# The second layer norm's scaling on the vector engine, and weight fetches and projections at other places of the plan

### What does this kernel compute?

```python
x = x + _L1_ffn_ref(_layernorm(x), ...)      # "moe"
x = x + _L1_attn_b_ref(_layernorm(x), ...)   # "rms"
x = x + _L1_ffn_ref(_layernorm(x), ...)      # "moe"

def _L1_ffn_ref(src, ...):
    ...                                       # 16 heads of 8, full softmax
    x = _layer_norm(src + attn, ln1_g, ln1_b)
    keys = (x @ router_w + router_b)[..., 0]
    expert_idx = jnp.remainder(jnp.floor(keys).astype(jnp.int32), 4)
    for e in range(4):
        h = jax.nn.relu(x @ W1[e] + b1[e])    # 128 -> 512
        y = h @ W2[e] + b2[e]                 # 512 -> 128
        ff_out = ff_out + jnp.where((expert_idx == e)[..., None], y, 0.0)
    return _layer_norm(x + ff_out, ln2_g, ln2_b)
```

### What was edited?

Everything lies in stream, but for one thing in the program: buffers of the feed-forward layers are given back after the last of them. Of the expert batches, DVE now does the k = 1 scaling always, and for the last batch the k = 0 scaling too; the reciprocal square root stays on POOL. There are six weight buffers instead of four, and three hidden ones instead of four; the first six weight fetches have rows of their own, four of them ahead of the scatter; the second expert product comes three units later. Projections take every second row. The router's mask and its triangle of ones are bf16.

```diff
-NWB = 4
+NWB, NHB = 6, 3
 ...
-            yield 18 + k, ("xT", n, k)
-            yield 22 + k, ("q", n, k)
-            yield 25 + k, ("k", n, k)
-            yield 28 + k, ("v", n, k)
+            yield 18 + 2 * k, ("xT", n, k)
+            yield 22 + 2 * k, ("q", n, k)
+            yield 26 + 2 * k, ("k", n, k)
+            yield 30 + 2 * k, ("v", n, k)
 ...
         for j in range(ET):
-            yield 54 if j < NWB else 85 + 8 * ((j - NWB) // 2), ("weights", n, j)
+            yield (37, 40, 43, 46, 63, 67)[j] if j < NWB else 88 + 8 * ((j - NWB) // 2), ("weights", n, j)
 ...
         for i in range(ET // 2 + 1):
-            yield min(83 + 8 * i, 120), ("w2", n, i)
-        yield 123, ("ystore", n)
-        yield 127, ("gather", n)
+            yield min(86 + 8 * i, 119), ("w2", n, i)
+        yield 121, ("ystore", n)
+        yield 126, ("gather", n)
 ...
-    mask = sb("mask", [P, NE, TPB + 1])
+    mask = sb("mask", [P, NE, TPB + 1], BF16)
+    counts = sb("triangle_and_ones", [P, 2, P], BF16)
 ...
+    def on_vector(n, k):
+        return n == NB - 1 or k == 1
+
+    def normalise(e, n, k, chain):
+        x = x1_of(n)
 ...
+        for t in range(TPB):
+            chain(e.tensor_scalar(x[:, t, :], x[:, t, :], mv2[:, k, t, 0:1], rs2[:, k, t:t + 1], ALU.subtract, ALU.mult))
+        chain.sync()
+        done(e.tensor_tensor(x, x, tiled(G2 if k else G1), ALU.mult))
+        done(e.tensor_tensor(x, x, tiled(B2 if k else B1), ALU.add))
+        if k == 0:
+            done(e.tensor_tensor(weighed, x, tiled(RW), ALU.mult))
+        else:
+            xb = c.x[:, n % B * TPB:(n % B + 1) * TPB, :]
+            done(e.tensor_tensor(xb, xb, x, ALU.add))
 ...
-                e.matmul(out, earlier, mask[:, :, :], start=True, stop=False, skip_group_check=True)
+                e.matmul(out, counts[:, 0, :], mask[:, :, :], start=True, stop=False, skip_group_check=True)
 ...
     def vector(e):
 ...
+            elif kind == "scale":
+                k = key[2]
+                if on_vector(n, k):
+                    chain = Chain(e, s_px if k else s_pc)
+                    chain.at(C_X * nth(n) + 2 if k else C_RW * nth(n) + C_OB + 2)
+                    chain.sync()
+                    normalise(e, n, k, chain)
 ...
     def gpsimd(e):
 ...
             done(e.tensor_scalar(rs2[:, k, :], mv2[:, k, :, 1], 1e-5, None, ALU.add))
             done(e.tensor_tensor(rs2[:, k, :], rs2[:, k, :], c.neghalf[:, :], ALU.pow))
-            for t in range(TPB):
 ...
+            if not on_vector(n, k):
+                normalise(e, n, k, chain)
```

More of the change, by code:

```diff
@@ L869, in before @@
         for k in range(2):
-            yield 18 + k, ("xT", n, k)
-            yield 22 + k, ("q", n, k)
-            yield 25 + k, ("k", n, k)
-            yield 28 + k, ("v", n, k)
+            yield 18 + 2 * k, ("xT", n, k)
+            yield 22 + 2 * k, ("q", n, k)
+            yield 26 + 2 * k, ("k", n, k)
+            yield 30 + 2 * k, ("v", n, k)
         if kind == "rms":
             for k in range(2):
-                yield 31 + k, ("q_sums", n, k)
-                yield 33 + k, ("k_sums", n, k)
-            yield 36, ("rsqrt", n)
+                yield 34 + k, ("q_sums", n, k)
+                yield 36 + k, ("k_sums", n, k)
+            yield 39, ("rsqrt", n)
         for k in range(2 * self.splits(n)):
@@ L955, in stream @@
     rb = wm[:, 4 * P + 2:4 * P + 3]
-    earlier, ones = rt[:, 0:P], rt[:, P:2 * P]
     hundreds = rt[:, 2 * P:2 * P + TPB]
@@ L994, in stream @@
     xs, xsT = sb("slots", [P, ET, D]), sb("slots_T", [P, ET * P])
-    hid = sb("hidden", [P, NWB, NF, P])
+    hid = sb("hidden", [P, NHB, NF, P])
     rk = sb("ranks", [P, NE, TPB + 1])
@@ L1020, in stream @@
     s_wl = [S(f"expert_weights_loaded{i}") for i in range(NWB)]
-    s_pc, s_dv, s_px, s_dw, s_rw = S("moe_pool_steps"), S("moe_vector_steps"), S("moe_pool_last_steps"), S("moe_vector_last_steps"), S("weight_rows_ready")
+    s_pc, s_dv, s_px, s_dw, s_rw = S("moe_token_steps"), S("moe_vector_steps"), S("moe_token_last_steps"), S("moe_vector_last_steps"), S("weight_rows_ready")
     s_var = [S(f"moe_variances_ready{k}") for k in range(2)]
-    NSET = 6
+    NSET = 7
     nth = lambda n: plan.count("moe", n)
@@ L1043, in tiled, with done @@
         return rows[:, row:row + 1, :].to_broadcast([P, TPB, D])
+    def on_vector(n, k):
+        return n == NB - 1 or k == 1
+    def normalise(e, n, k, chain):
+        x = x1_of(n)
+        def done(ins):
+            chain(ins)
+            chain.sync()
[9 more added lines that the diff above has]
+            done(e.tensor_tensor(xb, xb, x, ALU.add))
     def tensor(e):
@@ L1162, in tensor @@
                 out = c.ps[:, mbank(key), 0:NE * (TPB + 1)].rearrange("p (x t) -> p x t", x=NE)
-                e.matmul(out, earlier, mask[:, :, :], start=True, stop=False, skip_group_check=True)
+                e.matmul(out, counts[:, 0, :], mask[:, :, :], start=True, stop=False, skip_group_check=True)
                 for t in range(TPB):
-                    ins = e.matmul(out[:, :, t + 1:TPB + 1], ones, mask[:, :, t:t + 1].to_broadcast([P, NE, TPB - t]), start=False, stop=(t == TPB - 1), skip_group_check=True)
+                    ins = e.matmul(out[:, :, t + 1:TPB + 1], counts[:, 1, :], mask[:, :, t:t + 1].to_broadcast([P, NE, TPB - t]), start=False, stop=(t == TPB - 1), skip_group_check=True)
                 ins.then_inc(s_mf, 1)
@@ L1188, in tensor @@
                     for f in range(NF):
-                        ins = e.matmul(c.ps[:, mbank(key), (j % 2) * P:(j % 2 + 1) * P], hid[:, j % NWB, f, :], wb[:, j % NWB, NF * P + f * D:NF * P + (f + 1) * D], start=(f == 0), stop=(f == NF - 1))
+                        ins = e.matmul(c.ps[:, mbank(key), (j % 2) * P:(j % 2 + 1) * P], hid[:, j % NHB, f, :], wb[:, j % NWB, NF * P + f * D:NF * P + (f + 1) * D], start=(f == 0), stop=(f == NF - 1))
                 ins.then_inc(s_mf, 1)
@@ L1252, in scalar @@
             elif kind == "h":
-                if k >= NWB:
-                    e.wait_ge(s_mf, M.done(("w2", n, (k - NWB) // 2)))
+                if k >= NHB:
+                    e.wait_ge(s_mf, M.done(("w2", n, (k - NHB) // 2)))
                 for f in range(NF):
-                    ins = e.activation(hid[:, k % NWB, f, :], src[:, f * P:(f + 1) * P], ACT.Relu, bias=wb[:, k % NWB, EB1 + f:EB1 + f + 1])
+                    ins = e.activation(hid[:, k % NHB, f, :], src[:, f * P:(f + 1) * P], ACT.Relu, bias=wb[:, k % NWB, EB1 + f:EB1 + f + 1])
                 ins.then_inc(s_ed, 1)
@@ L1264, in vector @@
         e.memset(mask[:, :, :], 0.0).then_inc(s_set, 1)
+        e.tensor_copy(counts[:, :, :].rearrange("p a n -> p (a n)"), rt[:, 0:2 * P]).then_inc(s_set, 1)
         e.memset(xs[:, :, :], 0.0).then_inc(s_set, 1)
@@ L1462, in scale @@
             done(e.tensor_tensor(rs2[:, k, :], rs2[:, k, :], c.neghalf[:, :], ALU.pow))
-            for t in range(TPB):
[L1464 to L1475, removed]
+            if not on_vector(n, k):
+                normalise(e, n, k, chain)
+                assert chain.n == (C_X if k else C_RW)
         e.memset(v[:, :, :, :, HD:HD + 1], 1.0).then_inc(s_set, 1)
@@ L3083 @@
 LAYERS = ("alibi", "ffn0", "delta", "ffn1", "mamba", "stream")
+LAST_FFN = "ffn1"
 def program(nc, ins, out):
@@ L3094, in program @@
         s_wf = core.kept_sem("integer_weights_converted")
-        wint = core.sb("wint", [P, 9 * P], I32)
-        wffn = core.sb("wffn", [P, 9 * P], F32)
+        ffn_ctx = ExitStack()
+        wint = core.sb("wint", [P, 9 * P], I32, ffn_ctx)
+        wffn = core.sb("wffn", [P, 9 * P], F32, ffn_ctx)
         wg, wu, wd = wffn[:, 0:3 * P], wffn[:, 3 * P:6 * P], wffn[:, 6 * P:9 * P].rearrange("p (j d) -> p j d", j=3)
@@ L3128, in program @@
             core.end_layer()
+            if layer == LAST_FFN:
+                ffn_ctx.close()
         prev = core.prev
```

### What does the profiler show before the change?

The page is one execution under the profiler, slowest core; times in us unless marked ns, Lnnn a source line. Parts: engine busy times, 40 slices in busy tenths (PEclk is TensorE's granted clock), DMA queues, the critical chain, the costliest instruction groups (busy, mean ns, idle before and its releaser), DMA issues.

```text
span 4911.7 us, 93060 instructions
## 1 busy us (share of the span) xinstructions
PE 4005.2 (82%) x37312; PEld 1676.6 (34%) x37312; DVE 3175.2 (65%) x4623; ACT 2808.2 (57%) x5448; POOL 1173.4 (24%) x1398
## 2 busy tenths in 40 slices
PE   4888867778787677856989898989999999989872
PEld 2334333344343444541223232323222222323232
DVE  4777524445444377618977776767979998777821
ACT  2667623231312255514866677777988987767651
POOL 3221001010100023231233443423121213161424
PEclk7999989888987878857989898989999999989886
DMA  2222001010100000001122212132111111222112
GB/s 78 58 58 58 10 16 23 22 23 1 22 2 0 8 1 1 1 30 40 48 70 59 80 49 80 49 89 46 41 47 22 48 48 36 83 74 71 38 45 91
DMA packets 141119, 204.36 MB, mean 42 GB/s; under 512 B 51906, under 2 KB 88770, under 8 KB 140436
## 3 DMA queue, kind: packets, MB, share of 16 engines
q1 hardware_dynamic: 123924, 137.97, 11.6%
q0 software_dynamic: 16768, 60.49, 4.0%
HBM read 123.34 MB, written 64.68 MB: 38 GB/s over the span
## 4 chain that ended last, share of the span: by engine, by line
PE 57%; DVE 20%; ACT 7%; issue 6%; POOL 4%; DMA 2%; SPq 2%; another core or an unknown queue 2%; POOLq 0%; DVEq 0%; ACTq 0%
PE ps L1095 13%; PE ps L1068 8%; DVE stream_max_pieces L1294 8%; PE ps L1080 5%; PE ps L545 3%; PE ps L1867 3%; PE ps L1181 2%; PE ps L1189 2%; PE ps L504 2%; ACT stream_probs L1207 2%; PE ps L2558 1%; ACT stream_hidden L1256 1%; DVE mamba_conv_sum L2853 1%; PE ps L255 1%
## 5 line engine op out<-in xcount | busy, mean ns | idle before, releaser
L1294 DVE TENSOR_REDUCE stream_max_pieces<-ps 128x2 f32<-128x1024 f32 x1536 | 1797.0, 1217 | 438.2 <-PE ps L1080 361.7
L1207 ACT ACTIVATE stream_probs<-ps 128x512 f32<-128x512 f32 x3072 | 1654.7, 600 | 493.8 <-PE ps L1068 358.6
L1095 PE MATMUL ps<-stream_probs,stream_v 128*16 128x256 f32 x12288 | 1001.1, 399 | 22.4 <-issue 21.4
L1068 PE MATMUL ps<-stream_q_stack,stream_k_stack 51*128 51x512 bf16 x3072 | 705.9, 401 | 117.3 <-ACT stream_probs L1207 78.9
L1080 PE MATMUL ps<-stream_k_stack,stream_q_stack 48*128 48x512 bf16 x3072 | 678.0, 401 | 106.3 <-DVE stream_max_pieces L1294 70.7
L1068 PEld LDWEIGHTS ps<-stream_q_stack,stream_k_stack 51*128 51x128 bf16 x3072 | 184.7, 93 | 786.9 <-ACT stream_probs L1207 574.5
L684 DVE TENSOR_REDUCE alibi_max_pieces<-ps 128x2 f32<-128x1024 f32 (+3 forms) x384 | 355.4, 952 | 141.8 <-PE ps L529 132.8
L625 ACT ACTIVATE alibi_probs<-ps 128x512 f32<-128x512 f32 (+3 forms) x768 | 334.1, 493 | 178.0 <-PE ps L510 143.2
L1095 PEld LDWEIGHTS ps<-stream_probs,stream_v 128*16 128x16 f32 x12288 | 203.6, 95 | 673.6 <-issue 434.1
L309 POOL CAST stream_negmax_parts<-stream_negmax_t 128x32 bf16<-128x32 f32 x96 | 20.2, 210 | 1268.2 <-DVE stream_negmax_t L1283 1256.5
L1815 PE MATMUL ps<-delta_w_delta,ident 128*128 128x512 f32 x400 | 215.7, 671 | 62.3 <-DVE delta_branch_means L2189 28.3
(11 more groups left out here) (437 smaller groups left out, 5596.5 us busy)
## 6 DMA issues: line engine op xcount, KB each, us to landing
stream_q_terms_dram<-stream_q_parts SPq DMA_DIRECT2D x72, 256.0 KB
stream_k_terms_dram<-stream_k_parts SPq DMA_DIRECT2D x72, 256.0 KB
stream_q_stack<-stream_q_terms_dram SPq DMA_DIRECT2D x96, 192.0 KB
stream_k_stack<-stream_k_terms_dram SPq DMA_DIRECT2D x96, 192.0 KB
delta_v_shifted<-delta_v_padded SPq DMA_DIRECT2D x64, 158.0 KB, 3.5
alibi_q_terms_dram<-alibi_q_parts SPq DMA_DIRECT2D x24, 256.0 KB
alibi_k_terms_dram<-alibi_k_parts SPq DMA_DIRECT2D x24, 256.0 KB
alibi_q_stack<-alibi_q_terms_dram SPq DMA_DIRECT2D x32, 192.0 KB
```

What stands on the lines that cost most here:

```text
L1068: e.matmul(c.ps[:, ebank(key), :], ks[R, buf, pair, kt * P:(kt + 1) * P], qs[R, buf, pair, h * 512:h * 512 + 512], start=True, stop=True). ...
L1095: ins = e.matmul(c.ps[32 * j:32 * j + 16, 7, Q], v[:, b % 2, kt, GH * g + j, :], pr[:, (u + j // 2) % RP, j % 2, Q], start=(n == 0 and k = ...
L1207: e.activation(pr[:, u % RP, r, :], c.ps[:, ebank(key), :], ACT.Exp, scale=SCALE).then_inc(s_ed, 1)
L1294: e.tensor_reduce(mx[:, j % 2, kh, 4 * pair + qt % 4, :], c.ps[:, mbank(key):mbank(key) + 2, :], AXX, ALU.max).then_inc(s_md, 1)
```

### What were the times without the change?

| | |
|---|---|
| time, median of 3 runs | 4937.35 us (4929.33 to 4942.81) |
| the profiled execution's own time | 4913.45 us |
| its span in the profile | 4911.7 us |
| stream, from about | 2370 us to the end |
| PE, DVE, ACT, POOL busy over the span | 82%, 65%, 57%, 24% |
| granted TensorE clock, mean | 0.876 of full speed |
| 3700 to 3920 us (rms batches), busy of 220 us | PE 213.08, DVE 209.50, ACT 197.21, POOL 30.70 |
| 2820 to 3040 us (moe batches), busy of 220 us | PE 192.39, DVE 156.92, ACT 158.76, POOL 90.21 |
| 4800 to 4912 us (after the last unit), busy of 112 us | PE 29.12, DVE 9.23, ACT 14.01, POOL 43.20 |

### What happened to the run time?

The kernel now needs 1.1% more time.

The change makes the kernel slower. Its median is 4995.27 us (4977.19 to 5001.35, 9 runs) against 4930.72 us of the kernel before (10 runs); the ratio of runs set beside each other is 1.0112, with a 95% interval of 1.0088 to 1.0135, so some 55 us (the plain difference of all the medians is 65). The forecast was +19 us. The profiled execution took 4999.05 us.

A forecast was written before the change was run, and what follows sets the result against it. The prediction took PE, held by DVE through a two-buffer ring of reductions, to bound attention in stream; 65 + 6 - 8 - 16 - 28 = +19 us gave about 4955 us, between 4895 and 5005.

The forecast's parts named there:

- in attention PE, DVE and ACT are all nearly full: In stream's attention units all three are nearly full, so holding DVE longer than two reductions holds PE and the end.
- five such collisions: At five of eight expert batches DVE waits about 10.4 us for POOL's reciprocal root, then scales for 5.3: 65 us lost.
- two buffered reductions: In the two-buffer ring of max reductions, these hide some 2.4 of each collision's 15.7 us, so 13 us are lost.
- a sixth batch: At the fourth expert batch only the root's 2 us and the scaling count: 6 us lost.
- the end after the last unit: After stream's last attention unit the last scaling falls from 13.5 us on POOL to 5.3 on DVE: 8 us gained.
- bf16 ranks: In the router's ranks, bf16 takes about 2 of 3.37 us off PE eight times: 16 us gained.
- spreading the fetches: At the scatters and weight fetches, unknown-queue waits shrink some 4 us in seven batches: 28 us gained, least certain term.

### Why the forecast had the direction and not the size

The main cause of the slowdown is that DVE, going through its queue in order, comes to the second layer norm's scaling while POOL is still busy with the next batch's first one; it waits 10.5 us for the reciprocal root and then scales for 5.9, and attention stands still meanwhile. With this scaling given back to POOL and everything else of the change kept, the kernel takes 4902.16 us, 0.9955 of before; with this scaling alone put into the kernel before it takes 4997.71 us, 1.0142. With DVE's scaling placed ten units later, where the root is ready, it takes 4919.47 us, 0.998: most of the loss is the wait, not the work.

The forecast was +19 us. From the trace of the kernel before to that of the changed one, stream grew by 62.

The Trainium skill, "PSUM — Partial Sum Buffer", section "Engine vs sequencer instructions", says that VectorE's queue is strictly first in, first out. The trace agrees: DVE ran none of the reductions behind the scaling in the 10.5 us for which it waited, though PE had filled a buffer for the next one by 4421.48, as the wait began.

Point by point:

- That in attention PE, DVE and ACT are all nearly full. Only of PE is this so where the collisions lie: in units 16 to 31 of one such batch of the kernel before, PE was busy for 29.6 of 31.6 us, DVE for 25.9 and ACT for 21.9. It made no difference: PE, held by DVE, is the full one.
- That there would be five such collisions, with a wait of about 10.4 us and some 5.3 us of scaling each. Right: the traces show five, with 10.5 and 5.9 us.
- That two buffered reductions would hide 2.4 us, leaving 13 us each and 65 in all. This step failed. Between the changed kernel and the one with the scaling back on POOL, units 16 to 31 of the five batches differ by 245.6 - 160.6 = 85.0 us, 17.0 each. For a block of 16.4 us on DVE, PE stood still for 15.8, so the ring hid only 0.6. The reason lies in the state of the ring: the sum and the statistics had held DVE just before, PE had already waited 1.20 us for a buffer, and when the block began one of the two was full. PE filled the other in 0.39 us, did what else lay ahead in its queue and stopped 1.9 us into the block; a full buffer lets PE go on only when it has been reduced, and that came after the block. The other 1.2 us of the 17.0 were not taken apart. The granted clock over these units of one batch was 0.79 of full speed, against 0.95 with the scaling back on POOL. PE had no spare time to make it up: with the scaling back on POOL it is busy for 28.9 of 32.1 us there, and by unit 119 of the five batches only 3 of the 85 us were made up.
- That a sixth batch would cost 6 us. About right: its units 16 to 23 took 7.6 us longer than before, 5.3 longer than with the scaling back on POOL. DVE waited 1.0 us for the root there.
- That the end after the last unit would gain 8 us. Too small: 161.6 us became 141.3. The last scaling itself fell as forecast, from 13.5 to 5.9 us. With the scalings alone the end took 149.8 us, so about 12 of the 20 us belong to them, and 8 to the other parts. What the forecast left out of the 12: the end has three scalings that the change gives to DVE, and with POOL free two of DVE's small comparisons on the way from the router to the scatter fell from 2.24 and 2.14 us (at 4795.24 and 4797.74 us) to 0.19 and 0.17 (4897.30 and 4897.75).
- That bf16 ranks would take 16 us off PE. Their busy time fell by more, from 31.6 to 4.3 us in all, in f32 before and in bf16 after:

```profile
L1165 PE MATMUL ps<-stream_mask,stream_route 128*128 128x28 f32 (+7 forms) x128 | 26.8, 363 | 0.0
L1163 PE MATMUL ps<-stream_mask,stream_route 128*128 128x36 f32 x16 | 4.8, 393 | 29.5 <-DVE stream_mask L1376 24.5 <-DVE stream_max_pieces L1294 5.0
```

```profile
L1187 PE MATMUL ps<-stream_mask,stream_triangle_and_ones 128*128 128x32 bf16 (+3 forms) x64 | 2.8, 175 | 0.0
L1185 PE MATMUL ps<-stream_mask,stream_triangle_and_ones 128*128 128x36 bf16 x8 | 1.5, 186 | 33.7 <-DVE stream_mask L1406 27.8 <-DVE stream_max_pieces L1317 5.9
```

The units where the ranks lie (32 to 39) gained 14 us over seven batches in the kernel with the scaling back on POOL, near the forecast; other parts act there too, so this is no clean measure of the ranks.

- That spreading the fetches would gain 28 us by shorter waits on an unknown queue. This step failed too, and by more. The exponentials' waits of this kind were 88.5 us before and 96.0 after: they fell by 15 around the scatters and grew by 22 around the gathers. The units at the scatters gained 15 us. The forecast put the other end at nothing: the second expert product, the store and the gather were moved too, and the last eight units of six batches took 44 us longer, of which the first sixteen units of the next batches gave back about 23. With the old rows of all four put back in the changed kernel it takes 4999.51 us against 4995.27, which the noise does not part; in stream the new rows gain 11 us. Which of the three moves at the other end costs the 44 us no run shows.

So with the scaling back on POOL, stream is 27 us shorter than before, 21 of them after the last unit: ranks, fetches and projections together gave 6 us among the units, where the forecast had 44 for ranks and fetches. This is the larger error, 38 us; the five collisions, 85 us instead of 65, are the second. The end, some 20 us instead of 8, made up for 12 by effects that the forecast had not weighed. The main cause was forecast; that the sum came out with the right sign rests on it alone.

Open: what ACT waits for during the gathers. The profile names no releaser, and no run here took that wait apart.

### What carries over to other kernels?

Before giving work to an engine that a tight ring depends on, look at what the work waits for at its new place: here the operands came from a slower engine's queue, and the wait cost 11.7 us per batch against 5.3 for the work itself (71 us against 18 over the whole stage). Put such work behind the point where its operands are surely ready, which cost one row of the plan here (4995 to 4919 us). Count a ring's buffers as cover only where the trace shows them empty when the block begins: here an earlier block had just let them fill. A producer that is itself busy nearly all the time gets next to nothing back afterwards (3 of 85 us).

### What did the runs show of the hardware?

Some of DVE's small operations grew while POOL ran a pass with two inputs of 128x1024. In the kernel before, a cast of 128x8 elements on DVE took 2.20 us and ended with the POOL pass that had started ahead of it:

```profile
4587.80 2.20 DVE L1316 CAST stream_key_rounded<-stream_key_int 128x8 f32<-128x8 int32 x1
```

```profile
4587.61 2.36 POOL L1467 TENSOR_TENSOR stream_x<-stream_x,stream_rows 128x1024 f32<-128x1024 f32 x1
```

In the kernel after, with POOL free at that time, the same cast takes 0.17 us:

```profile
4462.40 0.17 DVE L1339 CAST stream_key_rounded<-stream_key_int 128x8 f32<-128x8 int32 x1
```

The Trainium skill, "SBUF — State Buffer", section "Summary: rules for kernel authors", says that the second to start of a GpSimd operation and certain VectorE operations is fully blocked until the first ends; this trace agrees, with 2.20 us against 0.17. Not every operation was held: a reduction of 128x1024 on DVE took 1.21 us at 4585.69, inside another such pass of POOL (4585.16, 2.38 us). That POOL runs fewer such passes works in the change's favour; no run measured by itself what that is worth.

The same scaling pass over eight 128x128 pieces took 6.2 to 6.9 us on POOL and 2.14 us on DVE, and each of the three passes over 128x1024 2.35 and 1.23 us. Moving the work did shorten it; it was its place in the queue that cost.
